# The score mask of a graph attention kernel: one VectorE operation of 512 columns, or four of 128

## The edit

`mask_scores` writes its 512 columns with four operations, one for each column of the group, and the last of the four signals TensorE.

```diff
-                dve.tensor_tensor(lmask[:, b].rearrange("p j (h n) -> p j h n", h=H),
-                                  rows.unsqueeze(3).to_broadcast([P, J, H, W]),
-                                  dist[:, b].unsqueeze(2).to_broadcast([P, J, H, W]),
-                                  ALU.subtract).then_inc(s_mask, 1)
+                for j in range(J):
+                    last = dve.tensor_tensor(lmask[:, b, j].rearrange("p (h n) -> p h n", h=H),
+                                             rows[:, j].unsqueeze(2).to_broadcast([P, H, W]),
+                                             dist[:, b, j].unsqueeze(1).to_broadcast([P, H, W]), ALU.subtract)
+                last.then_inc(s_mask, 1)
```

## The computation

```python
# one attention layer; xs = (h @ Ws) in 4 heads of 32
e = leaky_relu(alpha_s[src] + alpha_d[dst], 0.2)
ex = exp(e - segment_max(e, dst)[dst])
out = segment_sum(xs[src] * (ex / segment_sum(ex, dst)[dst]), dst)
# the relational layer
msg = xw[rel, src] + bias_term[rel]          # xw: h times 8 matrices
out = relu(segment_sum(msg * gate, dst) + h @ loop_weight)
```

## Where the time went without the edit

| What | Value |
|---|---|
| Time, median of 3 (lowest to highest) | 4213.99 us (4208.54 to 4214.14) |
| The profiled execution: its time, its span | 4209.38 us, 4207.4 us |
| Busy share of the span: PE, DVE, ACT, POOL | 65%, 59%, 46%, 73% |
| POOL in the chain that ended last | 55% of the span |
| Start of one gather to start of the next, undisturbed | 1.25 us, so 5.0 us a group |
| VectorE's waits for a landed group in attention (L833 <- SPq L277) | 199.2 us, 118 times |
| Stretches without a visit at the first two parts of layer three | 43.0 and 42.3 us |
| Idle time of POOL before the relational layer's gathers, for its table | 82.6 us |

### Profiler output for the unedited kernel

How to read it: one execution, slowest core, us unless ns; L and a number is a source line. 1 busy time by engine, 2 the same in 40 slices (tenths; PEclk the granted TensorE clock), 3 DMA queues, 4 the chain that set the end, 5 groups by cost and what they waited for, 6 DMA issues and landing times.

```text
span 4207.4 us, 82560 instructions
## 1 busy us (share of the span) xinstructions
PE 2752.9 (65%) x17143; PEld 2352.2 (56%) x17144; DVE 2502.0 (59%) x7378; ACT 1916.7 (46%) x3847; POOL 3051.3 (73%) x3145
## 2 busy tenths in 40 slices
PE   4776767776576777767757677677765555555555
PEld 3665656565565665656546566565654544444444
DVE  7776666666566666666656677776763223232323
ACT  2676566565465666556645566675652000000000
POOL 6777777776577777777567777777754777777776
PEclk7899888898789989889988799898986566566656
DMA  4222222222122222222222232323221222222221
GB/s 100 53 53 57 54 57 54 57 54 53 41 55 54 57 54 57 54 57 54 46 49 55 54 84 52 84 53 84 52 61 39 52 52 56 53 56 52 56 52 47
DMA packets 124080, 238.08 MB, mean 57 GB/s; under 512 B 51710, under 2 KB 69739, under 8 KB 123956
## 3 DMA queue, kind: packets, MB, share of 16 engines
q0 software_dynamic: 100352, 211.74, 21.7%
q10 hardware_dynamic: 22908, 23.85, 1.8%
q1 hardware_dynamic: 696, 1.20, 0.1%
HBM read 216.77 MB, written 19.81 MB: 56 GB/s over the span
## 4 chain that ended last, share of the span: by engine, by line
POOL 55%; issue 24%; PE 6%; DMA 5%; DVE 4%; DVEq 2%; ACT 2%; SPq 1%; ACTq 0%; POOLq 0%
POOL ring L316 55%; PE bank L559 3%; DMA ring<-xtab,idx_gat 3%; DMA ring<-gtab,idx_rel 1%; PE bank L553 1%; ACT pe_w L402 1%; PE bank L547 1%; DVEq L863 1%; SPq L280 1%; DVE acc L848 1%; PE bank L612 1%; DMA gtab<-gmsg 1%; ACT gmsg L441 1%; DVE lmask L839 1%; DVE dist L833 0%
## 5 line engine op out<-in xcount | busy, mean ns | idle before, releaser
L316 POOL DMA_INDIRECT ring<-xtab,idx_gat x2352 | 2291.4, 974 | 795.1 <-issue 668.0
L559 PE MATMUL bank<-ring,pe_w 128*128 x7104 | 1118.9, 306 | 362.8 <-issue 251.6
L559 PEld LDWEIGHTS bank<-ring,pe_w 128*128 128x128 f32 x7104 | 967.0, 211 | 519.6 <-issue 515.7
L316 POOL DMA_INDIRECT ring<-gtab,idx_rel x784 | 745.5, 951 | 322.0 <-issue 219.6
L547 PE MATMUL bank<-ident,lmask 128*128 128x128 f32 x3552 | 619.9, 301 | 432.9 <-DVE lmask L839 426.3
L390 ACT ACTIVATE relu<-bank,ad 128x512 f32<-128x512 f32 x888 | 610.2, 687 | 599.6 <-PE bank L547 590.1
L559 PE MATMUL bank<-ring,lmask 128*128 x2368 | 512.4, 396 | 468.7 <-DVE lmask L1051 468.7
L559 PEld LDWEIGHTS bank<-ring,lmask 128*128 128x128 f32 x2368 | 460.9, 295 | 520.5 <-issue 519.6
L402 ACT COPY pe_w<-bank 128x512 f32<-128x512 f32 x888 | 515.5, 581 | 516.2 <-PE bank L553 489.4
L547 PEld LDWEIGHTS bank<-ident,lmask 128*128 128x128 f32 x3552 | 432.4, 153 | 567.6 <-DVE lmask L839 562.7
L839 DVE TENSOR_TENSOR lmask<-ring,dist 128x512 f32<-128x512 f32 x888 | 615.1, 693 | 207.1 <-issue 207.1
(11 more groups left out here) (140 smaller groups left out, 887.5 us busy)
## 6 DMA issues: line engine op xcount, KB each, us to landing
ring<-xtab,idx_gat POOLq DMA_INDIRECT x2352
gtab<-gmsg ACTq DMA_DIRECT2D x25, 512.0 KB, 2.8
ring<-gtab,idx_rel POOLq DMA_INDIRECT x784
xtab<-stage ACTq DMA_DIRECT2D x9, 399.0 KB, 4.4
x_nm<-in_x_dram ACTq DMA_DIRECT2D x2, 768.0 KB, 5.9
out_dram<-x_nm ACTq DMA_DIRECT2D x3, 384.0 KB
xtab<-stage ACTq DMA_DIRECT2D x3, 332.5 KB, 4.1
wr_sb<-in_L_gnn_W_dram ACTq DMA_DIRECT2D x1, 512.0 KB, 8.3
```

Of the source, the lines that this page charges most:

```text
L316: pool.indirect_dma_start(ring[:, g % RING, j, 0:width], None, table, bass.IndirectOffsetOnAxis(idx[:, g, j:j + 1], 0)).then_inc(s_row[g % ...
L559: last = pe.matmul(ps_sum[b][:, 0:width], lhsT=weights[:, b, j, :], rhs=ring_flat[:, bass.ds(slot * (J * RW) + j * RW, width)], start=(j = ...
```

## Expected

GpSimd's gathers (5.0 us a group) bound the kernel while VectorE waits for landed groups, VectorE's visits (2.59 us) where they have fallen behind. 31 + 8 + 11 us gave 50 us slower, predicted as 4262 us, range 4238 to 4290.

## Timing with the edit

The kernel now needs 0.77% more time.

| What | Before | After |
|---|---|---|
| Time, median of 4 runs each (lowest to highest) | 4213.44 us (4208.54 to 4214.14) | 4245.40 us (4240.45 to 4247.44) |
| Ratio, 95% interval | | 1.0077 [1.0059, 1.0094] |
| Span of the profiled execution | 4207.4 us | 4241.7 us |
| Layer one, first gather to the next layer's first gather | 1045.3 us | 1037.5 us |
| Layer two, the same | 1036.4 us | 1033.9 us |

The kernel became 32 us slower, and the layers show that this is the sum of a loss and a gain: layer three grew by 44.5 us, layers one and two became 7.8 and 2.5 us shorter.

The account below looks back on a forecast made before the run.

Parts of the forecast that it names:

- its sum of 50 us: Whole kernel: 31 us and 8 us in layer three plus 11 us at the ends of layers one and two.
- The cost of the four operations: VectorE's score mask, every visit: four operations take about 1.03 us for one of 0.69, some 0.35 us more.
- Layers one and two hide the longer visit behind the gathers: While VectorE waits for landed groups: a visit of 2.94 us fits under the gathers' 3.3, hiding most of 311 us.
- Slack in layer three: Visits before the last gather wait at 2834 us: 36 us of slack absorb most of 44 us, leaving 8.
- the 127 visits: Layer three, before the last gather wait: 329 of 445 us, parts about 80; their added 44 us overrun slack by 8.
- the 89 visits behind the last landing in the chain of waits: Layer three after 2834 us: these visits pay the longer visit in full, 31 us.
- The ends of layers one and two: After each layer's last landing: 16 visits in layer one, about as many in two, 32 x 0.35 = 11 us.

## Review

### Why the prediction came out as it did: right in the way it went, 17 us too high

The kernel became slower, 4213.4 to 4245.4 us, because VectorE's visit (its work on one group of edges and one window of nodes) grew from 2.59 to 2.80 us, and layer three of the attention pays that nearly in full in the 216 visits behind its first part (the first of the stretches of some 43 us in which VectorE finishes windows and makes no visits). These visits took 41.5 us longer from the first to the last, where 216 x 0.206 would be 44.5; with 3 us ahead of that part layer three grew by 44.5 us. With four operations in layer three alone the kernel took 42.5 us more (1.0103 [1.0088, 1.0118]), and layers one and two kept their lengths within 2 us. Against this stands a gain of 10 us in layers one and two, where the gathers became shorter. The prediction had 4262 us, with a range from 4238 to 4290; its sum of 50 us on 4214 makes 4264, two more than it says.

- **The cost of the four operations.** The prediction took 0.25 us for each further operation, from six others in a row, and so 0.35 us more a visit. Measured are 0.205 us for each further one, the four together in 0.90 us, and 0.21 us more a visit. This term was two thirds too large, and 0.21 us lies below the 0.26 to 0.45 us that the range was built on; the row that it was taken from was a different operation (a scaling by two values for each partition, six of which start 0.256 us apart), and not a subtraction of two tensors. The Trainium skill's page "VectorE: DVE Perf Modes", in its section on the TRN2 errata, gives 58 + columns cycles at 0.96 GHz for an SBUF operation, from which an estimate for 128 columns is 194 ns, and it says that many small tiles pay the fixed part each time where a large one pays it once; the trace agrees, with 205 ns from start to start, 6% above that estimate, and with 0.90 us for the four where the one took 0.69.
- **Layers one and two hide the longer visit behind the gathers.** This was right: VectorE's waits for landed groups took it up, and fell from 155.2 to 48.8 us in these two layers.
- **Slack in layer three: this is the step that failed.** The prediction let the 127 visits that come first behind the first part of layer three have 36 us of slack, as they took 127 x 2.59 = 329 us of a stretch of 445 us with two parts of about 40 us, and charged in full only the 89 visits behind the last landing in the chain of waits. There was no slack: in that stretch the trace lists no wait of VectorE for a landed group, and 125 of these visits took 360.2 us before and 386.6 after, 0.21 us more each. The 36 us were the loop's own: the visit at the start of a loop body, each eighth, takes 4.40 us in place of 2.59, which makes 25 us, and the two visits behind each such start, in part waiting for a sum of TensorE, take 11 us more, so that the mean is 2.88 us. A landing on the chain of waits does not say that the visits had been waiting.
- **The two errors nearly cancelled.** Too much for a visit (0.35 for 0.21 us) and too few visits (89 in full, and 8 us for the rest, in place of 216) made 39 us of what was 44.5. That the time fell into the range is in part luck: with the measured 0.206 us a visit, the prediction's own path gives 18 us for the 89 visits, nothing for the 127 and 7 us for the ends of layers one and two, which comes to 4239 us, at the lower end of the range.
- **The ends of layers one and two.** The prediction charged 32 visits there, 11 us; the time from the last gather to the next layer's first grew by 3.4 and 6.2 us, together 9.5. The size came out, but 32 visits at the measured 0.206 us make only 6.6 of it; for the rest no run shows a cause.
- **Shorter gathers: not in the prediction at all.** It took GpSimd's gathers as 1.25 us apart, whatever VectorE does. From the first gather to the last, layers one and two became 11.2 and 8.6 us shorter, as fewer gathers were held up by a score mask. The sum by what was measured is 44.5 + 9.5 - 19.9 = 34.1 us, against 34.3 us between the two profiled spans. With four operations in layers one and two alone the same showed: 8.7 and 8.2 us shorter from the first gather to the last, and ends 4.8 and 4.7 us longer.

That the loss is VectorE's own time, and not the later signal to TensorE, was shown by one operation of 512 columns with its signal in its old place and a further operation of 128 columns behind it: the visit grew to 2.79 us and layer three by 37 us all the same. And in the changed kernel VectorE waits less than before for the turned scores that ScalarE hands on, 1.4 us in all of the span where it was 12.4.

Not settled: with four operations in layers one and two alone the time stayed the same (1.0001 [0.9992, 1.0010]), although these two layers were 7.5 us shorter; layer three, whose code was that of before, took 9 us more. Its gathers do not account for that, as VectorE waited 0.6 us for landed groups behind its first part; the cause stays open. The layer lengths are of one execution each, and the unchanged relational layer alone varied by 4.5 us between traces.

### What to carry to other kernels

Slack is read from the engine's waits for the thing in question (here the landed groups), and not from the length of a stretch less the count of iterations times the shortest iteration: in that the starts of loop bodies (4.40 us for 2.59) look like slack. Price an added operation by the start-to-start spacing of the same kind of operation. And where GpSimd issues gathers, a VectorE operation on two SBUF tensors can cost them time as well (up to 0.5 us for one gather here), so a change of its length can show up in stages that the gathers bound.

### What the runs showed of the hardware

A gather of GpSimd that starts while the score mask of 512 columns (VectorE, 692 ns) runs is held until about that operation's end. In the kernel before, layers one and two, by the time from the mask's start to the gather's start (worked out from the starts in the trace; an undisturbed gather takes 945 ns; the first row is taken up at the end):

| Started after the mask's start | Gathers | Mean ns |
|---|---|---|
| 4 to 30 ns | 7 | 946 |
| 58 to 97 ns | 5 | 1429 |
| 100 to 200 ns | 23 | 1384 |
| 200 to 300 ns | 3 | 1262 |
| 300 to 400 ns | 33 | 1151 |
| 400 to 500 ns | 138 | 1041 |
| 500 to 600 ns | 37 | 961 |
| 600 to 700 ns | 27 | 945 |

Because two gathers take 2.50 us and a visit 2.59, a held gather comes to start at the same place of the next visit, and the gathers fall into step: 1.04 and 0.94 us in turn at a visit of 2.59 us, 1.11 and 0.94 at 2.66 us (two operations of 256), 1.15 and 1.03 at 2.79 us (512 and 128). With four operations of 128 columns the hold of about 0.1 us is too short for the 0.30 us by which a visit is longer than two gathers, and they slip past each other. That the operation's width sets the longest hold, and that this decides whether they fall into step, is what these four traces agree on; it is not shown for other visits or widths.

The Trainium skill's page "SBUF — State Buffer", section "SBUF: two separate sides", has VectorE and GpSimd share a pair of ports, which a VectorE operation with two SBUF inputs holds for its whole length against a GpSimd operation that reads SBUF. The trace agrees in that a gather waits for the mask's end. By the same section of the Trainium skill's page whichever starts first holds the pair for its whole length. In the other direction the trace shows less than that: of the 888 masks 799 started while a gather was under way, and 797 of these took their usual 691 to 694 ns. Only where the two started within 30 ns of each other, the gather at most 30 ns behind the mask or 5 ns ahead of it, did the gather go first: that happened 12 times, the gathers took their usual 943 to 948 ns, and the masks took 718 to 753 ns.
